# Row moments, a first block in halves and shorter GpSimd chains in a macaron layer

### What does this kernel compute?

```python
x = L0_attn_hidden                                   # (8, 512, 128)
x = x + 0.5 * ffn(layernorm(x), router_w, gate_w, up_w, down_w)
x = x + attn(layernorm(x), W_ctrl, b_ctrl, W_block, ...)
x = x + 0.5 * ffn(layernorm(x), router_w, gate_w, up_w, down_w)

def ffn(x, ...):
    topk_p, topk_i = top_k(softmax(x @ router_w.T), 2); topk_p /= topk_p.sum(-1)
    for e in experts:
        mask = (topk_i == e).any(-1)
        mean_w = (topk_p * (topk_i == e)).sum() / max(mask.sum(), 1)
        out += mask * (silu(x @ gw.T) * (x @ uw.T) @ dw.T) * mean_w

def step(vec, St, u, r, c, ca, sa, qt, kt, vt, at, bt):   # attn, over 512 steps
    vp = vec.reshape(b, 64, 2) @ W_block; x1, x2 = vp[..., 0], vp[..., 1]
    vec = u * stack([x1*ca - x2*sa, x1*sa + x2*ca]) + r * c
    delta = vt - St.T @ kt                                 # q and k are of unit length
    St = at * St + bt * outer(kt, delta)
    read = St.T @ qt
```

### What does the change do?

In the routers, `bn_stats` and `bn_aggr` give mean and variance of each row; rows are scaled before they are transposed, four tiles of a block on VectorE and four on ScalarE. The picks of the first 16 tiles are made before the logits of the last 16. Prefix sums are scans. The gather list is written ahead of the scatter list. Block 0 of the attention is loaded, added and normalised in two halves; the weighted sines of that block are made on VectorE instead of ScalarE; its decay lanes come ahead of its keys. On GpSimd, rotation maps are composed in pairs, and the delta terms of one row of a quarter are made by one instruction (`qk` is laid out for it).

```diff
             def router(u0, phase):                      # VectorE
-                link(dve.tensor_reduce(rsum[:, ts], x_block, AX.X, ALU.add))
-                link(dve.tensor_scalar(rmean[:, ts], rsum[:, ts], 1.0 / D, None, ALU.mult))
-                dve.tensor_tensor(rx[:, n], x_block, over(rmean[:, ts], 2, D), ALU.subtract).then_inc(r_centered, 1)
...
+            def block_moments(n, b0=0, b1=B):
+                for b in range(b0, b1):
+                    last = dve.bn_stats(halves[:, b, :], X[:, n * B + b, :])
+                link(last)
+                for b in range(b0, b1):
+                    last = dve.bn_aggr(moments[:, n * B + b, :], halves[:, b, :])
+                return last
+            def reciprocal_spreads(n0, n1):
+                ts = slice(n0 * B, n1 * B)
+                link(dve.reciprocal(spreads[:, 1, ts], spreads[:, 0, ts]))
+            def normalised(n, to, b0, b1):
+                for b in range(b0, b1):
+                    m = n * B + b
+                    last = dve.tensor_scalar(to[:, b, :], X[:, m, :], moments[:, m, 0:1], spreads[:, 1, m:m + 1],
+                                             ALU.subtract, ALU.mult)
+                return last
...
+                    block_moments(n).then_inc(r_var, 1)
+                    dve.wait_ge(r_std, NB * phase + n + 1)
+                    reciprocal_spreads(n, n + 1)
+                    ts = slice(n * B + 4, (n + 1) * B)
+                    dve.scalar_tensor_tensor(spreads[:, 2, ts], moments[:, ts, 0], -1.0, spreads[:, 1, ts],
+                                             ALU.mult, ALU.mult).then_inc(r_bias, 1)
+                    normalised(n, rx[:, n], 0, 4).then_inc(r_rows, 1)
...
-                link(dve.tensor_tensor(lg, lg, per_tile(rstd), ALU.mult))
...
-                pick(m1, z)
-                link(dve.scalar_tensor_tensor(z2, m1, -1e4, z, ALU.mult, ALU.add))
-                pick(m2, z2)
+                dve.wait_ge(turn_free, u0 + HALF_TURNS + RING_CREDIT)
+                picks(0)
+                dve.wait_ge(turn_free, u0 + ROUTER_TURNS + RING_CREDIT)
+                picks(1)
...
-                while step < TILES:
-                    dve.tensor_copy(dst[:, 0:step, :], src[:, 0:step, :])
-                    link(dve.tensor_tensor(dst[:, step:, :], src[:, step:, :], src[:, 0:TILES - step, :], ALU.add))
...
-                for e in range(1, E):
-                    link(dve.tensor_tensor(first[:, e:e + 1], first[:, e - 1:e], need[:, e - 1:e], ALU.add))
+                link(dve.tensor_tensor_scan(upto.rearrange(flat), restart[:, :, :].rearrange("p e m -> p (e m)"),
+                                            whole.rearrange(flat), 0.0, ALU.mult, ALU.add))
...
+                link(dve.tensor_tensor_scan(through, ones[:, 0:E], need, 0.0, ALU.mult, ALU.add))
...
             def router(u0, phase):                      # ScalarE
-                        act.activation(rsq[:, n % 2], rx[:, n], ACT.Square).then_inc(r_squared, 1)
+                def late_rows(n):
+                    act.wait_ge(r_bias, NB * phase + n + 1)
+                    for b in range(4, B):
+                        m = n * B + b
+                        last = act.activation(rx[:, n, b, :], X[:, m, :], ACT.Identity, bias=spreads[:, 2, m:m + 1],
+                                              scale=spreads[:, 1, m:m + 1])
+                    last.then_inc(r_rows_late, 1)
...
             def attention():                            # VectorE
-                combine(0, 0)
-                layernorm(0, X[:, 0:B, :])
+                first_block()
...
                 late_layernorms()
+                lane_sums(0)
                 dve.wait_ge(k_squared, 1)
...
-                lane_sums(0)
                 key_norms(0)
...
+            def first_block():
+                xb, yb = X[:, 0:B, :], ys[:, 0].rearrange("p c (b d) -> p c b d", d=D)
+                for half, landed in enumerate((y_half_in, y_in[0])):
+                    bs = slice(4 * half, 4 * half + 4)
+                    dve.wait_ge(landed, 16 * TOP_K)
+                    for c in range(TOP_K):
+                        link(dve.tensor_tensor(xb[:, bs], xb[:, bs], yb[:, c, bs], ALU.add))
+                    block_moments(0, 4 * half, 4 * half + 4).then_inc(var_ready, 1)
+                    dve.wait_ge(std_ready, half + 1)
+                    link(dve.reciprocal(spreads[:, 1, bs], spreads[:, 0, bs]))
+                    normalised(0, xn, 4 * half, 4 * half + 4).then_inc((xn_half_ready, xn_ready)[half], 1)
...
             def late_layernorms():
...
-                    link(dve.tensor_reduce(lsum[:, ts], x_block, AX.X, ALU.add))
-                    link(dve.tensor_scalar(lmean[:, ts], lsum[:, ts], 1.0 / D, None, ALU.mult))
...
-                    link(dve.tensor_tensor(sq, to, to, ALU.mult))
-                    link(dve.tensor_reduce(lssq[:, ts], sq, AX.X, ALU.add))
+                    link(block_moments(n))
...
                 dve.sem_inc(late_sums, 1)
+                first_spread()
...
+            def first_spread():
+                dve.wait_ge(sines_done, 1)
+                for c in range(2):
+                    for r in range(2):
+                        w_r, w_other = (lc[:, L_WB + 2 * c + k:L_WB + 2 * c + k + 1] for k in (r, 1 - r))
+                        dve.tensor_scalar(rot_rows[:, r, c, :], cos_a, w_r, None, ALU.mult)
+                        last = dve.tensor_scalar(part[:, r, c, :], sin_a, w_other, None, ALU.mult)
+                    last.then_inc(sincos_ready, 1)
...
-LANES_AT = 2
+LANES_AT = (0, 2)                                       # block 0, later blocks
...
             def stage(n, U, first=False):               # ScalarE
-                        if b >= 6:
-                            spread(0, b - 6, first=True)
...
             def rotation(n):                            # GpSimd
-                for g in range(NG):
+                for r in range(2):
+                    for k, to in enumerate((pair_map, other)):
+                        last = pool.tensor_tensor(to[:, r], over(second_map[:, r, k], 1, 3), first_map[:, k], ALU.mult)
...
+                for h in range(NG // 2):
...
             def read_terms(n):                          # GpSimd
-                    for d in range(r + 1):
-                        last = pool.tensor_tensor(terms[:, k % 4, 0:n_c, :, HD + d], de_c[:, cs, r - d, :],
-                                                  over(qk_c[:, d, cs, r], 2, HD), ALU.mult)
-                    last.then_inc(terms_ready, 1)
+                    pool.tensor_tensor(terms[:, k % 4, 0:n_c, :, HD:HD + r + 1],
+                                       de_c[:, cs, 0:r + 1, :].rearrange("p c s j -> p c j s"),
+                                       over(qk_c[:, cs, r, 0:r + 1], 2, HD), ALU.mult).then_inc(terms_ready, 1)
```

More of the change, by code:

```diff
@@ L272, in macaron_kernel @@
         q_state = att.take(P * HD).rearrange("p (t i) -> p t i", i=HD)
[L273 removed]
+        qk = att.take(CK * P).rearrange("p (c x) -> p c x", x=CK * CK)
         delta = att.take(P * HD).rearrange("p (t j) -> p t j", j=HD)
@@ L452, in ln_turns @@
             def ln_turns(u, layer):
-                pe.wait_ge(xn_ready, layer + 1)
+                if layer:
+                    pe.wait_ge(xn_ready, layer + 1)
                 for half in range(2):
+                    if not layer:
+                        pe.wait_ge((xn_half_ready, xn_ready)[half], 1)
                     pe.wait_ge(turn_free, u + half + 1)
@@ L465, in router @@
                     if kind == "T":
-                        pe.wait_ge(r_centered, NB * phase + n + 1)
+                        pe.wait_ge(r_rows, NB * phase + n + 1)
                         for half in range(2):
+                            if half:
+                                pe.wait_ge(r_rows_late, NB * phase + n + 1)
                             pe.wait_ge(turn_free, u + 1)
@@ L725, in ln_part, with root @@
             def ln_part(layer):
[L726 to L730, removed]
+                for half in range(2):
+                    ts = slice(4 * half, 4 * half + 4)
+                    act.wait_ge(var_ready, 2 * layer + half + 1)
+                    act.activation(spreads[:, 0, ts], moments[:, ts, 1], ACT.Sqrt, bias=eps_ln).then_inc(std_ready, 1)
             def router(u0, phase):
                 u = u0
+                def root(n):
+                    act.wait_ge(r_var, NB * phase + n + 1)
+                    act.activation(spreads[:, 0, n * B:(n + 1) * B], moments[:, n * B:(n + 1) * B, 1], ACT.Sqrt,
+                                   bias=eps_ln).then_inc(r_std, 1)
+                def late_rows(n):
[5 more added lines that the diff above has]
+                    last.then_inc(r_rows_late, 1)
+                root(0)
+                late_rows(0)
                 for kind, n in ROUTER_ORDER:
                     if kind == "T":
-                        act.wait_ge(r_centered, NB * phase + n + 1)
-                        if n >= 2:
```

(136 more changed lines are left out.)

114 lines of the change are left out of this document (48 added, 66 removed).

### What did one profiled run look like?

The page is one execution under the profiler, slowest core; times in us unless marked ns, Lnnn a source line. Parts: engine busy times, 40 slices in busy tenths (PEclk is TensorE's granted clock), DMA queues, the critical chain, the costliest instruction groups (busy, mean ns, idle before and its releaser), DMA issues.

```text
span 1158.2 us, 19190 instructions
## 1 busy us (share of the span) xinstructions
PE 819.8 (71%) x5196; PEld 678.5 (59%) x5197; DVE 837.6 (72%) x1784; ACT 483.8 (42%) x874; POOL 696.9 (60%) x939
## 2 busy tenths in 40 slices
PE   6179999997596983279638964602075689999990
PEld 6169999997344443144434433302054589999990
DVE  5765555554757999899998999897855755565553
ACT  3554444442358452524652455201125544444440
POOL 2026777764009894598969895989700077767750
PEclk9989999999695976579565976555665789999996
DMA  9101111111300000000000000000032011111115
GB/s 363 73 14 47 48 48 46 47 45 42 134 0 37 19 0 1 0 19 0 1 0 1 1 1 0 1 0 1 0 158 115 18 48 48 48 46 49 46 35 224
DMA packets 16213, 52.80 MB, mean 46 GB/s; under 512 B 5464, under 2 KB 5856, under 8 KB 15392
## 3 DMA queue, kind: packets, MB, share of 16 engines
q1 hardware_dynamic: 7072, 33.57, 7.4%
q0 software_dynamic: 9088, 18.63, 5.1%
HBM read 35.53 MB, written 16.65 MB: 45 GB/s over the span
## 4 chain that ended last, share of the span: by engine, by line
PE 44%; DVE 29%; POOL 13%; issue 6%; ACT 5%; DMA 2%; DVEq 0%; SPq 0%; POOLq 0%; ACTq 0%; PEldq 0%
PE gate_up_ps L538 22%; PE xt_eo_ps L548 11%; DVE gate_up_ps L1504 4%; DVE arena L1459 3%; DVE arena L1498 3%; POOL arena L1679 3%; DVE arena L1485 3%; PE turn L478 2%; DVE xt_eo_ps L1495 2%; DVE arena L1488 2%; PE turn L598 2%; PE turn L496 2%; PE xt_eo_ps L525 1%; DMA arena<-y_dram 1%; ACT arena L781 1%
## 5 line engine op out<-in xcount | busy, mean ns | idle before, releaser
L538 PE MATMUL gate_up_ps<-arena 128*128 128x128 f32 x2272 | 280.4, 277 | 0.0
L538 PEld LDWEIGHTS gate_up_ps<-arena 128*128 128x128 f32 x2272 | 268.5, 194 | 0.0
L1629 POOL DMA_INDIRECT arena<-xn_dram,token_of x142 | 141.2, 994 | 186.6 <-DVE token_of L1231 142.3
L1638 POOL DMA_INDIRECT y_dram<-arena,dest_of x142 | 143.3, 1009 | 86.5 <-issue 54.7
L804 ACT ACTIVATE arena<-gate_up_ps 128x512 f32<-128x512 f32 x142 | 84.8, 598 | 168.2 <-PE gate_up_ps L538 168.2
L548 PE MATMUL xt_eo_ps<-arena 128*128 x1136 | 150.2, 275 | 1.3 <-DVE arena L1266 1.3
L548 PEld LDWEIGHTS xt_eo_ps<-arena 128*128 128x128 f32 x1136 | 138.3, 192 | 1.7 <-issue 1.7
L1257 DVE TENSOR_TENSOR arena<-arena,gate_up_ps 128x512 f32<-128x512 f32 x142 | 97.5, 687 | 54.0 <-ACT arena L804 30.4
L1273 DVE COPY arena<-arena 128x512 f32 x142 | 61.3, 431 | 77.9 <-issue 77.0
L810 ACT ACTIVATE arena<-arena 128x512 f32 x142 | 89.6, 631 | 58.0 <-PE gate_up_ps L538 56.6
L1746 POOL TENSOR_TENSOR arena<-states,arena 128x512 f32<-128x512 f32 x64 | 81.1, 1267 | 41.3 <-DVE arena L1459 26.6
(11 more groups left out here) (253 smaller groups left out, 1608.4 us busy)
## 6 DMA issues: line engine op xcount, KB each, us to landing
arena<-y_dram SPq DMA_DIRECT2D x16, 512.0 KB, 4.7
xn_dram<-arena SPq DMA_DIRECT2D x10, 512.0 KB, 2.6
arena<-gate_wt SPq DMA_DIRECT2D x2, 2048.0 KB, 9.9
arena<-up_wt SPq DMA_DIRECT2D x2, 2048.0 KB, 14.3
arena<-down_wt SPq DMA_DIRECT2D x2, 2048.0 KB, 18.7
arena<-xn_dram,token_of POOLq DMA_INDIRECT x142, 2.5
y_dram<-arena,dest_of POOLq DMA_INDIRECT x142, 2.3
X<-hidden SPq DMA_DIRECT2D x4, 512.0 KB, 6.1
```

The source lines that it names most:

```text
L538: last = pe.matmul(ps[:, k % 2, c * P:(c + 1) * P], weights[:, k % 2, c * P:(c + 1) * P], xsT[:, k % 2, :], start=True, stop=True)
L1629: pool.indirect_dma_start(out=rows[:, k, :], out_offset=None, in_=xn_dram, in_offset=bass.IndirectOffsetOnAxis(ap=token_of[:, j:j + 1], ax ...
L1638: pool.indirect_dma_start(out=y_dram, out_offset=bass.IndirectOffsetOnAxis(ap=dest_of[:, j:j + 1], axis=0), in_=eo[:, j % STORES, :], in_o ...
```

### How fast was the old version?

| what | before |
|---|---|
| median of 3 runs (lowest to highest) | 1161.69 us (1158.89 to 1163.76) |
| profiled execution: its time, its span | 1160.3 us, 1158.2 us |
| busy TensorE / VectorE / ScalarE / GpSimd | 819.8 / 837.6 / 483.8 / 696.9 us |
| mean granted TensorE clock | 0.81 |
| chain that ended last: TensorE / VectorE / GpSimd / ScalarE | 44% / 29% / 13% / 5% |
| VectorE busy from 420 to 800 us | 353 of 380 us |
| granted clock at 80-100, 100-300, 860-1100 us | 0.81, 0.96, 0.88 |

### What did the forecast say?

VectorE was taken to bound the kernel wherever the change acts, except inside the two expert loops. Routers 13, block 0 9.5 and GpSimd 5 us sum to 27.5 us saved, so 1134 us, range 1120 to 1149.

### What happened to the run time?

Run time went down by 1.6%.

| what | changed kernel | before, on the same chip |
|---|---|---|
| first timing, median | 1144.03 us of 4 runs (1140.73 to 1145.42) | 1162.72 us of 4 runs |
| ratio, 95% interval | 0.9843 (0.9816 to 0.9871) | |
| timed again on another chip | 1142.37 us of 5 runs (1141.86 to 1146.56) | 1164.00 us of 9 runs |
| ratio, 95% interval | 0.982 (0.9799 to 0.9841) | |
| profiled execution: its time, its span | 1140.73 us, 1138.7 us | |

What follows compares the result with a forecast made beforehand.

Steps and rivals of the forecast that it cites:

- Routers, 9 us off each in picks and ranks: Both routers: half the picks run behind logits still to come, scans replace doubling sums and serial adds; 9 us off each.
- Routers, 2.5 us given back in later logits: Routers: rows must be scaled before they are transposed, so first logits come later; 2.5 us taken off, two routers 13 us.
- Halves, 3 us: Block 0 of the attention: halves let the normalisation overlap the loads and itself, about 3 us.
- Sines off ScalarE and decay products ahead, the key norm earlier by another 6 us: Block 0: weighted sines off ScalarE, decay products out from between key squares and key roots; key norm another 6 us earlier.
- GpSimd, 5 us of 27 us saved: Recurrences: fewer delta instructions and paired maps save some 27 us on GpSimd; 5 us counted, as VectorE sets the pace.
- The clock as the way to slower: Both expert loops: TensorE's granted clock at 0.81, before 0.96 and 0.88, costs some 60 us; kernel about 1194 us.

### Why was the prediction partly right?

The main cause of the gain of 18.7 to 21.6 us is shorter chains on VectorE in the two routers; GpSimd's paired rotation maps and the halved normalisation ahead of block 0 come behind it. With the old routers put back the kernel took 1152.05 us, where the changed kernel took 1142 to 1144, and the traces put 9.2 us of that into the routers. With the rotation maps stepped one by one it took 1146.99 us, beside 1142.37, and the recurrences 6.5 us more. The halves, with the new moments, brought 3.0 us by the traces; no run undoes them.

- *Direction and range.* Forecast 1134 us, range 1120 to 1149; measured 1144.03, and 1142.37 when timed again. The sum was 27.5 us where 18.7 and 21.6 were measured, and 19.5 between the profiled spans. Two misses, 3.6 us in the routers and 4.4 us in block 0, make up these 8 us; smaller gains and losses elsewhere cancel.
- *Routers, 9 us off each in picks and ranks: right in the first, too much in the second.* In the first router the stretches fell from 9.69 to 4.52 us and from 9.04 to 5.26 us. In the second they fell from 8.27 and 9.04 us to the same lengths, 7.5 us in all: the forecast took the first router's 9.69 us for both, which held a table load of 1.28 us that the second did not have.
- *Routers, 2.5 us given back in later logits: too small.* The logits of the first router came 3.84 us later, those of the second 3.2 us, because the moments (1.66 and 0.65 us), the root (0.31), the scaling (1.04) and in the first router a table load (1.28) now stand in a row ahead of the first transposes. Up to their first one-hot compares the routers were worth 5.1 and 4.3 us, together 9.4 in place of 13; of this, 1.5 us was lost again in the one-hot stretches behind, which does not look like the new routers' doing in the first: there the old ones, put back, took as long.
- *Halves, 3 us: right in size.* From the last expert matmuls to block 0's first projection it took 21.8 us before and 18.8 after. The new moments are in these 3.0 us as well as the halves.
- *Sines off ScalarE and decay products ahead, the key norm earlier by another 6 us: wrong, and the largest miss.* From block 0's first projection to its key norm (the reciprocal of the key roots, with which VectorE starts on the keys) it took 59.1 us before and 57.4 after, 1.6 us less. The forecast let VectorE set the pace throughout and counted what left ScalarE. But the chain runs over TensorE up to 333 us, and then over three normalisations and three decay products on VectorE, beside a GpSimd that the early sines start at 334.6 us. Normalisations that take 1.2 us each beside a resting GpSimd took 2.42 us and, two of them together, 6.67 us, and the six instructions 15.7 us; with the sines behind them they took 4.4 us and the key norm came at 348.44 in place of 353.83. Then the first sum of the block waited 4.77 us for GpSimd, and recurrence 1 started 2 us later than in the changed kernel. With the sines back on ScalarE the key norm came at 351.83, and from the first projection to recurrence 1 it took 200.3 us, in the changed kernel 200.8, before 204.5. So VectorE and GpSimd set block 0's pace within a few us of each other, and none of the 3.7 us gained there hangs on the move of the sines. Which of the other parts brought them, no run separates.
- *The contention.* The Trainium skill, "GPSIMD Engine Reference", section Specifications, says that GpSimd's SBUF interfaces are shared with VectorE, and that VectorE instructions with two SBUF inputs contend with it. The traces agree: a decay product took 2.44 us beside GpSimd and 0.29 without, while a product of 1024 elements with one of its two inputs in PSUM took 1.23 us beside GpSimd.
- *GpSimd, 5 us of 27 us saved: right in size, and the maps carry it.* Recurrences 1 to 3 gained 5.6 us up to the third quarter's sums of the last one, while GpSimd's busy time fell by 12.7 us, from 696.9 to 684.2. With ten delta instructions put back, the recurrences took the same 310.5 us, since VectorE was not waiting for them: that part of the forecast saving brought nothing. With single maps they took 317.0. The maps count because they stand in the rotation, for whose end the first sums of a block wait.
- *The clock as the way to slower: not seen.* From its first row copy to its last expert matmuls, expert loop 1 took 200.7 us before and 199.9 after; from the first row copy of expert loop 2 to the end it took 227.6 and 228.6 us.

What stays open: with the sines back on ScalarE the kernel timed 1138.05 us, 4 to 6 us below the changed kernel, but on another chip and with overlapping intervals for the nearer pair (0.9768 to 0.9813 against 0.9799 to 0.9841). On that same chip the kernel with ten delta instructions, whose sines are on VectorE, took 1142.70 us. The traces account for about 0.5 us of this up to recurrence 1. About 5 us of a run's end go with the clock of the attention's last matmuls, and whether that explains the rest is not shown.

### What carries over to other kernels?

Before taking work off one engine so that another can start early, look at what the late starter runs beside: here an early GpSimd cost VectorE 5.5 us in three normalisations, and the move brought nothing. A shorter instruction stream on an engine pays where another engine waits for its end (the rotation) and not where it has slack (the terms). When a step is moved ahead of a pipeline's first stage, add up its whole row, with the round trip to the other engine and the table load. When a step is cut into halves, compare the traces where both halves are done: the first transposes alone would have shown 5.6 us for the halves, where 3.0 us reached the next step.

### What did the runs show of the hardware?

- A short VectorE product with both inputs in SBUF can last about as long as a GpSimd product beside it: two of 0.29 us became 2.44 and 2.31 us, beside GpSimd products of 3.3 and 2.38 us. GpSimd loses too: its 1024-element products, 2.35 us alone, took 3.3 us beside the normalisations.
- Eight `bn_stats` of 128 elements took 1.66 us in a row and eight `bn_aggr` 0.65 us; a scan over 256 elements took 0.70 us, where an elementwise step of that size takes 0.43.
- TensorE's granted clock stood at 1.00 or at 0.50 in the same late matmuls of two executions of nearly the same program, its two levels of 2.4 and 1.2 GHz; in the 29 us before them, TensorE was busy for 6.0 and 5.8 us in the two.
